# Segment sums of a state-space layer: a VectorE scan over broadcast log decays in place of matmuls

**Profiler page.** The page is one execution under the profiler, slowest core; times in us unless marked ns, Lnnn a source line. Parts: engine busy times, 40 slices in busy tenths (PEclk is TensorE's granted clock), DMA queues, the critical chain, the costliest instruction groups (busy, mean ns, idle before and its releaser), DMA issues. The chain is left out here.

```text
span 1985.0 us, 27776 instructions
## 1 busy us (share of the span) xinstructions
PE 1822.2 (92%) x9420; PEld 1196.6 (60%) x9420; DVE 1315.0 (66%) x1731; ACT 1017.8 (51%) x1369; POOL 468.9 (24%) x338
## 2 busy tenths in 40 slices
PE   6979999999999999799999768989888989799998
PEld 5743334334433443587888546766766767588886
DVE  6868886887788688345334478777778687443443
ACT  4568886886788688232222264354353543352221
POOL 5630000000000000142011246506417236361110
PEclk9989999999999999799999888998998989899999
DMA  2110001000100100331011230010010100331110
GB/s 94 36 43 1 1 2 43 1 1 2 43 1 2 64 1 1 130 109 57 13 63 64 78 109 1 28 37 11 21 32 11 53 0 21 122 112 64 64 43 22
DMA packets 36503, 79.38 MB, mean 40 GB/s; under 512 B 3376, under 2 KB 3504, under 8 KB 36272
## 3 DMA queue, kind: packets, MB, share of 16 engines
q1 hardware_dynamic: 36400, 78.00, 11.6%
HBM read 61.21 MB, written 16.78 MB: 39 GB/s over the span
## 5 line engine op out<-in xcount | busy, mean ns | idle before, releaser
L549 ACT ACTIVATE at_probs<-at_slot 128x1024 f32<-128x1024 f32 x512 | 496.6, 1029 | 128.7 <-PE at_slot L694 125.6
L694 PE MATMUL at_slot<-at_q_stack,k_stack 128*128 128x512 f32 x1024 | 318.5, 425 | 6.1 <-ACT at_probs L549 5.0
L694 PEld LDWEIGHTS at_slot<-at_q_stack,k_stack 128*128 128x128 f32 x1024 | 168.2, 188 | 245.0 <-ACT at_probs L549 184.9
L588 DVE TENSOR_TENSOR at_sums<-at_sums,at_probs 128x2048 f32<-128x2048 f32 x128 | 295.1, 2305 | 16.7 <-ACT at_probs L549 14.6
L1098 PE MATMUL f_gu_ps<-f_u_hi,f_gu_hi 128*128 128x512 f32 x704 | 281.6, 400 | 10.4 <-issue 7.2
L1098 PE MATMUL f_gu_ps<-f_u_lo,f_gu_hi 128*128 128x512 f32 x704 | 281.4, 400 | 0.0
L705 PE MATMUL at_pv<-at_probs,v_all 128*32 128x512 f32 x2048 | 272.7, 605 | 0.1
L588 DVE TENSOR_TENSOR at_sums<-at_probs 128x2048 f32<-128x2048 f32 x64 | 146.8, 2294 | 104.5 <-ACT at_probs L549 104.5
L1026 DVE SCALAR_TENSOR_TENSOR f_h<-f_gu_ps,f_scale,f_act_g 128x512 f32<-128x512 f32 x88 | 66.0, 750 | 215.2 <-ACT f_act_g L967 215.0
L967 ACT ACTIVATE f_act_g<-f_gu_ps,f_scale 128x512 f32<-128x512 f32 x88 | 60.6, 689 | 236.4 <-PE f_gu_ps L1098 236.4
L1098 PEld LDWEIGHTS f_gu_ps<-f_u_hi,f_gu_hi 128*128 128x128 f32 x704 | 134.4, 191 | 44.0 <-issue 9.2
(11 more groups left out here) (228 smaller groups left out, 3252.4 us busy)
## 6 DMA issues: line engine op xcount, KB each, us to landing
f_stage<-w_ffn SPq DMA_DIRECT2D x22, 512.0 KB, 3.8
f_stage<-w_ffn SPq DMA_DIRECT2D x22, 256.0 KB, 4.0
qkv_x<-x SPq DMA_DIRECT2D x16, 256.0 KB, 2.6
at_y<-x SPq DMA_DIRECT2D x4, 1024.0 KB, 5.5
x_next<-x_after_attention SPq DMA_DIRECT2D x4, 1024.0 KB, 7.9
f_y<-x_after_attention SPq DMA_DIRECT2D x4, 1024.0 KB, 5.6
x_next<-x_after_ffn SPq DMA_DIRECT2D x4, 1024.0 KB, 6.8
ss_res<-x_after_ffn SPq DMA_DIRECT2D x16, 256.0 KB, 2.6
```

Source lines behind the costliest of these rows:

```text
L549: act.activation(wide, slots[i % 3][:, :, :].rearrange("p h t -> p (h t)"), ACT.Exp, scale=SCALE).then_inc(exp_done, 1)
L588: dve.tensor_tensor(acc[:, :], first, probs[:, n % RING, :], ALU.add).then_inc(dve_added, 1)
L694: last = pe.matmul(slots[i % 3][:, h, :], k_stack[:, g, s * P:(s + 1) * P], q_stack[g % 2][:, 2 * half + h, :], start=True, stop=True)
```

**Timings so far.**

| | us |
|---|---|
| median of 3 runs | 1989.6 (1985.28 to 1992.13) |
| the profiled execution, own time | 1986.7 |
| its span | 1985.0 |
| busy TensorE / VectorE / ScalarE / GpSimd | 1822.2 / 1315.0 / 1017.8 / 468.9 |

**Task.**

```python
        dt = jax.nn.softplus(dt + dt_bias)
        A = -jnp.exp(A_log)
        dA = jnp.exp(dt * A)
...
        def step(h, inp):
            x_t, B_t, C_t, dt_t, dA_t = inp
            h = h * dA_t[:, :, None, None] + (dt_t[:, :, None] * x_t)[..., None] * B_t[:, None, None, :]
            y = jnp.einsum('bhpn,bn->bhp', h, C_t)
            return (h, y)
        _, ys = jax.lax.scan(step, h0, (xs, Bs, Cs, dts, dAs))
        y = ys.transpose(1, 0, 2, 3) + D_skip[None, None, :, None] * x
        y = y.reshape(b, l, D_INNER)
        y = y * jax.nn.silu(gate)
        var = jnp.mean(y * y, axis=-1, keepdims=True)
        y = y * jax.lax.rsqrt(var + EPS) * norm_w
        return jnp.einsum('bld,do->blo', y, W_out)
```

**Change tried.** The logs of a whole block are turned once on TensorE (`turn_la`), copied out of PSUM by VectorE and stored to HBM as one row of 128 tokens for each chunk and head. From there DMA broadcasts rows of eight heads to all 128 partitions, into a ring of four parts (two chunks) that is `mix` itself. VectorE sums each half part of 512 elements in place with one scan, `state = (state + log) * after`, where the mask `after` is 0 up to and including the partition's own token and 1 behind it, so it also resets at each head. ScalarE takes exp in place, 1024 elements at a time. The spreads, the high and low parts and the segment matmuls are gone; the mask multiply takes 1024 elements instead of 512. The total decay is now two matmuls (up to, beyond) summed in PSUM instead of one with ones.

```diff
-    PART = 4
+    DT_COL = 32
+    PART = 8
     PARTS = SSM_HEADS // PART
+    RING = 4
...
+    la_dram = nc.dram_tensor("ss_la_by_head", [J, SSM_HEADS * P], F32, kind="Internal").ap()
...
-    order = [("conv", 0), ("out", -1), ("conv", 1), ("conv", 2), ("conv", 3), ("conv", 4), ("cb", 0)]
-    order += [("conv", n) for n in range(5, CONV_TILES)]
+    order = [("conv", 0), ("out", -1), ("conv", 1), ("conv", 2), ("conv", 3), ("conv", 4), ("cb", 0), ("conv", 5), ("la", 0)]
+    order += [("conv", n) for n in range(6, CONV_TILES)]
...
-        beyond_r = sb("beyond_r", [P, P], F32R)
-        ones = sb("ones", [P, P])
+        after = sb("after", [P, PART // 2, P])
...
+        la_wide = sb("la", [P, 2 * J, SSM_HEADS])
+        la = la_wide[:, 0:J]
         decay = sb("decay", [P, 3, J * SSM_HEADS])
-        spread = [sb(f"spread_{n}", [P, PART, P], F32R) for n in ("hi", "lo")]
-        la_hi = sb("la_hi", [P, J, SSM_HEADS], F32R)
-        la_lo = sb("la_lo", [P, J, SSM_HEADS], F32R)
-        mix = sb("mix", [P, SSM_HEADS, P])
+        la_rows = sb("la_rows", [J * SSM_HEADS, P])
+        mix = sb("mix", [P, RING, PART, P])
...
+                    def load_la(q):
+
+                        for p in range(PARTS):
+                            i = (PARTS * q + p) % RING
+                            sp.dma_start(mix[:, i].rearrange("p h t -> p (h t)"),
+                                         la_dram[q, p * PART * P:(p + 1) * PART * P].partition_broadcast(P)
+                                         ).then_inc(la_landed[i], 16)
+
+                    sp.wait_ge(la_rows_made, b + 1 + PRIME)
+                    sp.dma_start(la_dram.rearrange("q (h t) -> (q h) t", t=P), la_rows[:, :]).then_inc(la_stored, 16)
+                    sp.wait_ge(la_stored, 16 * (b + 1))
+                    sp.wait_ge(inside_done, J * b + PRIME)
+                    load_la(0)
+                    sp.wait_ge(w_split, len(pieces))
+                    load_la(1)
                     for q in range(J):
                         k, c = q % 2, J * b + q
+                        if q + 2 < J:
+                            sp.wait_ge(inside_done, c + 1 + PRIME)
+                            load_la(q + 2)
...
+                pool.affine_select(out=after[:, :, :], in_=after[:, :, :], compare_op=ALU.is_ge, fill=0.0, base=-1,
+                                   pattern=[[0, PART // 2], [1, P]], channel_multiplier=-1).then_inc(masks_made, 1)
...
-                    pool.wait_ge(la_made, b + 1)
                     for q in range(J):
                         c = J * b + q
-                        for p in range(PARTS):
-
-                            i = PARTS * q + p
-                            pool.wait_ge(seg_done, J * PARTS * b + i + PRIME)
-
-                            for dst, log in list(zip(spread, (la_hi, la_lo)))[q == 0:]:
-                                last = pool.tensor_tensor(
-                                    dst[:, :, :], upto[:, :].unsqueeze(1).to_broadcast([P, PART, P]),
-                                    log[:, q, p * PART:(p + 1) * PART].bitcast(F32).unsqueeze(2).to_broadcast(
-                                        [P, PART, P]), ALU.mult)
-                            last.then_inc(spread_made, 1)
...
                         for p in range(PARTS):
-                            i = PARTS * q + p
-                            act.wait_ge(seg_done, J * PARTS * b + i + 1 + PRIME)
-                            if p == 0:
-                                act.wait_ge(w_split, len(pieces))
-                                act.wait_ge(inside_done, J * b + q + PRIME)
-                            act.activation(mix[:, p * PART:(p + 1) * PART, :].rearrange("p h t -> p (h t)"),
-                                           seg[(i + 1) % 2][:, :], ACT.Exp).then_inc(seg_exp, 1)
-                            if p == 1 and q == 0:
-                                act.wait_ge(sums_done, b + 1)
-                                act.wait_ge(state_made, J * b + PRIME)
-                                act.wait_ge(across_read, J * b + PRIME)
-                                act.wait_ge(tail_made, J * b + PRIME)
-                                act.activation(decay[:, :, :].rearrange("p a n -> p (a n)"),
-                                               proj[at["decay", 0] % 2][:, 0:3 * J * SSM_HEADS], ACT.Exp).then_inc(decay_made, 1)
-                                act.wait_ge(decay_made, b + 1 + PRIME)
-                                for g in range(GROUPS):
-                                    rows = slice(32 * g, 32 * g + 32)
-                                    heads = decay[rows, 2, :].rearrange("p (q g h) -> p q g h", q=J, g=GROUPS)
-                                    last = act.activation(state_decay[rows, :, :], heads[:, :, g, :], ACT.Copy)
-                                last.then_inc(state_decay_made, 1)
-                            elif p == 1:
-                                square_y(b, q - 1)
-                                open_gate(b, q)
-                                turn_y(b, q - 1)
+                            i = (PARTS * q + p) % RING
+                            act.wait_ge(summed, J * PARTS * b + PARTS * q + p + 1)
+                            wide = mix[:, i].rearrange("p h t -> p (h t)")
+                            act.activation(wide, wide, ACT.Exp).then_inc(seg_exp, 1)
+                        if q == 0:
+                            act.wait_ge(sums_done, b + 1 + PRIME)
+                            act.wait_ge(state_made, J * b + PRIME)
+                            act.wait_ge(across_read, J * b + PRIME)
+                            act.wait_ge(tail_made, J * b + PRIME)
+                            act.activation(decay[:, :, :].rearrange("p a n -> p (a n)"),
+                                           proj[at["decay", 0] % 2][:, 0:3 * J * SSM_HEADS], ACT.Exp).then_inc(decay_made, 1)
+                            act.wait_ge(decay_made, b + 1 + PRIME)
+                            for g in range(GROUPS):
+                                rows = slice(32 * g, 32 * g + 32)
+                                heads = decay[rows, 2, :].rearrange("p (q g h) -> p q g h", q=J, g=GROUPS)
+                                last = act.activation(state_decay[rows, :, :], heads[:, :, g, :], ACT.Copy)
+                            last.then_inc(state_decay_made, 1)
+                        else:
+                            square_y(b, q - 1)
+                            open_gate(b, q)
+                            turn_y(b, q - 1)
...
-                def spread_high(b, p):
-
-                    if p:
-                        dve.wait_ge(seg_done, J * PARTS * b + p + PRIME)
-                    else:
-                        dve.wait_ge(la_made, b + 1)
-                    dve.tensor_tensor(
-                        spread[0][:, :, :], upto[:, :].unsqueeze(1).to_broadcast([P, PART, P]),
-                        la_hi[:, 0, p * PART:(p + 1) * PART].bitcast(F32).unsqueeze(2).to_broadcast([P, PART, P]),
-                        ALU.mult).then_inc(high_spread, 1)
+                                      ALU.max).then_inc(la_made, 1)
+
+                def rows_la(b):
+
+                    dve.wait_ge(la_turned, b + 1 + PRIME)
+                    dve.tensor_copy(la_rows[:, :], proj[at["la", 0] % 2][0:J * SSM_HEADS, 0:P]).then_inc(la_rows_made, 1)
+
+                def sum_logs(b, q, p):
+
+                    i = (PARTS * q + p) % RING
+                    dve.wait_ge(la_landed[i], 16 * (J * PARTS // RING * b + (PARTS * q + p) // RING + 1))
+                    wide = mix[:, i].rearrange("p h t -> p (h t)")
+                    for k in range(2):
+                        half = wide[:, k * BLOCK:(k + 1) * BLOCK]
+                        last = dve.tensor_tensor_scan(half, half, after[:, :, :].rearrange("p h t -> p (h t)"), 0.0,
+                                                      ALU.add, ALU.mult)
+                    last.then_inc(summed, 1)
 
...
                 def chunk(b, q):
                     c = J * b + q
                     if q == 0:
-                        spread_high(b, 1)
                         dve.wait_ge(tok_stored, CONV_TILES * (b + 1) + PRIME)
...
-                    if q == 0:
-                        spread_high(b, 2)
-                        spread_high(b, 3)
...
                     for p in range(PARTS):
                         dve.wait_ge(seg_exp, PARTS * c + p + 1 + PRIME)
-                        part = mix[:, p * PART:(p + 1) * PART, :]
+                        part = mix[:, (PARTS * q + p) % RING]
                         dve.tensor_tensor(part, part, cb[:, q, :].unsqueeze(1).to_broadcast([P, PART, P]),
                                           ALU.mult).then_inc(mix_made, 1)
-                        if p == 1 and q:
+                        if p == 0 and q:
                             y_low(b, q - 1)
+                    if q < J - 1:
+                        sum_logs(b, q + 1, 0)
...
```

(126 more changed lines are left out.)

**Predicted.** The prediction took TensorE and VectorE together to bound the state-space stage. With +25 us of work and -40 us of waits, VectorE's path became about 15 us shorter, so 1974 us; range 1942 to 2005 us.

**Effect.** The kernel now needs 1.0% less time.

The changed kernel takes 1967.4 us (median of 4 runs, 1965.8 to 1970.6), against 1988.6 for the kernel before in the same runs: a ratio of 0.9895, 95% interval 0.9873 to 0.9917, so 21 us faster. The profiled execution took 1966.9 us, its span is 1965.2 us.

The account below looks back on a forecast made before the run.

Parts of the forecast that it names:

- The price of the scans: State-space stage, VectorE: 64 added scans of 512 elements cost 43 us at 0.68 us each, 87 us at twice that.
- The relief of the mask multiplies: State-space stage, VectorE: with less GpSimd work in SBUF, mask multiplies give back about half of 55 us, 28 us.
- The two sums: State-space stage, VectorE: work changes by +1 to +45 us, some +25 in the middle; waits change by -40 us.
- The waits: State-space stage: VectorE's waits for TensorE fall by 40 us, 20.5 before adding the inside product and 20 of similar waits.
- the wait ahead of adding the inside product: State-space stage: VectorE's 20.5 us wait for TensorE before it adds the inside product nearly vanishes.
- The step that read the stage as bound by TensorE and VectorE together: State-space stage, about 540 us: TensorE busy 26.5 of 30 us, VectorE 25.1; a gain on one is limited by the other.
- The strongest way to the other side: State-space stage: scans cost 1.36 us each, collide with GpSimd, VectorE's waits stay; about 2015 us; slower by over 0.3%: 0.24.

**Why the prediction was right, and where its sum was made up otherwise.**

The prediction gave 1974 us, 1942 to 2005, and faster as the likeliest; the kernel took 1967.4 us, 21 us less than before.

**The main cause.** The change pays, scans and all, because GpSimd no longer does most of its multiplies in SBUF beside VectorE. The changed kernel with as many multiplies of the same size put back on GpSimd, for nobody to read, took 2003.2 us, 36 us more, and the gain was gone; VectorE, with the same instructions, was then busy 39.5 us longer (1328.9 to 1368.4), so the time went into the slowing itself. With the segment matmuls put back instead, the changed kernel took 1974.0 us, 7 more, and two thirds of the gain stayed. The kernel before with nothing taken out but GpSimd's spreads took 1960.3 us, 28 us less than before, with all segment matmuls running. In that kernel the matmuls weigh more: without the segment matmuls alone it took 1965.1 us, 23 less, and without both 1954.5 us, 34 less.

The slowing can be read off one stretch of the changed kernel's timeline, where GpSimd's two remaining products meet VectorE's work (start, length, engine line operation, xcount). VectorE:

```profile
1342.90 2.31 DVE L1749 TENSOR_TENSOR_SCAN ss_mix<-ss_mix,ss_after 128x512 f32<-128x512 f32 x2
1345.13 2.86 DVE L1768 TENSOR_TENSOR ss_dtx<-ss_x_tok,ss_dt 128x1024 f32<-128x1024 f32 x1
1347.92 2.35 DVE L1777 TENSOR_TENSOR ss_mix<-ss_mix,ss_cb 128x1024 f32<-128x1024 f32 x2
1350.19 4.03 DVE L1749 TENSOR_TENSOR_SCAN ss_mix<-ss_mix,ss_after 128x512 f32<-128x512 f32 x2
1354.14 3.13 DVE L1790 SCALAR_TENSOR_TENSOR ss_y<-ss_across,ss_decay,ss_y 128x64 f32<-128x64 f32 x16
```

GpSimd in the same stretch:

```profile
1344.58 2.34 POOL L1485 TENSOR_TENSOR ss_y<-ss_x_tok,ss_heads 128x1024 f32<-128x1024 f32 x1 [48.22 <-ACT ss_x_tok L1562]
1349.09 2.94 POOL L1492 TENSOR_TENSOR ss_tail_x<-ss_dtx,ss_decay 128x1024 f32<-128x1024 f32 x1 [2.17 <-ACT ss_decay L1620]
```

`dtx` takes 2.86 us beside the first product and 1.22 us in the next chunk, alone; two scans take 4.03 us beside the second product and 2.31 us alone. The Trainium skill, GPSIMD Engine Reference, section "Specifications", says that GpSimd's way into SBUF is shared with VectorE and that VectorE's instructions with two SBUF inputs contend for it. By that rule, the traces agree: the gate multiply, with both inputs in SBUF, has a mean of 1371 ns in the kernel before, 1226 without the spreads and 1668 with multiplies put back into the changed kernel, while the addition of the inside product, with one input in PSUM, stays at 1211 to 1219 ns in the same three.

The lengths in this stretch look like waiting rather than like sharing. `dtx` ends at 1347.99, about its own length alone after GpSimd's first product ends at 1346.92. The second mask multiply begins at 1349.05, just before GpSimd's second product, and is not slowed (1.21 us); it is that product that stretches, to 2.94 us where its fastest takes 1.90. The first of the two scans behind it takes 2.92 us and ends at 1353.11, again about its own length after the product's end at 1352.03, and the second takes 1.19. So whichever of the two engines begins second seems to wait for the other to end; that is a reading of this stretch, not tried by itself.

**The price of the scans**, put between 43 and 87 us, came out at its upper end: 87.7 us busy, 1.20 us for one in the median and 1.42 in the mean, since some run beside GpSimd. The Trainium skill, DVE: opcode table, instruction layouts, handler registers and perf-mode slots, section "Datapath and trigger behaviour", says that this scan runs at half throughput. The rows agree: a multiply of 512 elements takes 0.68 us at best and one of 1024 takes 1.22, so 512 elements more cost 0.54 us; twice that plus the remaining 0.14 is 1.22, and the scan's median is 1.20.

**The relief of the mask multiplies**, put at half of the possible 55 us, 28, was mis-sized: it is 98.7 - 52.0 = 47 us. Of that, the kernel before without spreads shows 27.5 (98.7 to 71.2). Twice as wide an instruction gives some 4.5 more, by the fastest ones (1.21 us for 1024 elements, 2 x 0.676 for twice 512). The rest came with the new order, which no run here parted.

**The two sums.** The middle of the prediction came out by luck. The scans cost some 22 us more of VectorE's time than its middle of about 65, and the mask multiplies gave 19 more than its 28: 87.7 - 46.7 - 14.4 (VectorE's spreads) is +26.6 where it had +25. In the stage VectorE's work grew by less, 11.7 us, as other instructions got shorter too, above all the decay of `state` (10.5 to 6.5 us), the first tap of the convolution (24.7 to 21.6) and the gate multiply (21.9 to 19.6). The waits were to shrink by 40 us; VectorE's idle time fell by 36.4. But the wait ahead of adding the inside product, which was nearly to vanish, only fell from 20.5 to 11.2 us. The waits ahead of `dtx` (11.8 us), the mask multiply (5.5) and VectorE's spreads (4.2) went entirely, and the wait for the lines of the convolution grew from 35.5 to 46.9. So the stage is 24.7 us shorter, where the forecast had 15. The profiled executions differ by 5 us less, since attention began 4.2 us later in the trace of the changed kernel; that start varies from 120.5 to 126.4 us over all kernels tried, and why is open.

**What bounds the stage.** The step that read the stage as bound by TensorE and VectorE together held, but not as an average. Without the scans the kernel took 1933.2 us: only 34 of their 87.7 us came off, and by the traces of the stage only 24. In the third of the four blocks, the two middle chunks that hold scans are as long without them: chunk 1 took 20.2 us both times, chunk 2 18.3 and 17.9. VectorE then waits instead, 31.5 us for the inside product (11.2 with the scans) and 33.9 us for the output projection (16.2). My reading of the program's order is a loop that has slack on VectorE: inside product, gate, transposes, high and low half of `y`, projection, next inside product. Chunk 0 has no projection behind it, and there the scans show: 17.0 us with them, 11.2 without. No run tried this reading.

**The ledger**, by medians: before 1988.6; neither spreads nor segment matmuls 1954.5; the changed kernel without its scans 1933.2; with them 1967.4. Removal gave 34 us, the ring, the wide instructions and VectorE's vanished spreads 21 (5.5 of it is a wait that the edit itself had added to the run of 1954.5), and the scans took 34 back. By the length of the stage in the four traces, 578.2, 548.5, 529.1 and 553.5 us, it is 30, 19 and 24, so the terms are known only within 10 us.

**Not additive.** In the kernel before, the spreads were worth 28 us alone and 11 once the segment matmuls were gone (1965.1 to 1954.5), the matmuls 23 us alone and 6 once the spreads were gone (1960.3 to 1954.5). Spreads and matmuls waited for each other, 14.4 us on TensorE's side and 78.1 us on GpSimd's for the high parts alone; my reading is that taking either away lets the other off. How the 23 us split between TensorE's time and GpSimd's was not tried.

**The strongest way to the other side**, 2015 us, took scans of about 1.36 us that collide with GpSimd, and VectorE's waits staying. The first came (1.42 us in the mean), the second did not: the waits fell. Near that time the kernel came only with GpSimd's load put back, 2003.2 us.

**What to carry to other kernels.**

When an engine that looks idle (here GpSimd, 24% busy) slows the one on the path, its instructions are paid for in the other's durations: compare the minimum and the mean of one instruction shape, look up what ran beside the slow ones, and count that before the work that the change is named for. Two costs that wait for each other are not to be added; take each away alone and both together. New work on an engine cost next to nothing in the chunks where that engine would otherwise have waited, and most of its length in the one where it would not, so price it by the chunk and not by the stage. One trace can differ from the median of its kernel by as much as the effect: here a stage measured between the same two instructions gave 24 us where the medians gave 34.

**What the runs showed of the hardware.**

- A VectorE multiply of 128x1024 with both inputs in SBUF takes 1.22 us alone and 2.86 beside a GpSimd product of 2.34 us. An addition of the same size with one input in PSUM took 1.21 us alone and 1.21 in the midst of a row of GpSimd multiplies (at 1506.16 us of the kernel with them put back).
- GpSimd is slowed as well: its product of 128x1024 takes 1.90 us at best and 2.94 when it begins beside a multiply of VectorE.
- A scan along 512 elements takes 1.20 us in the median where a multiply takes 0.68 at best; with GpSimd's multiplies put back, 1.81 in the mean.
- A load that broadcasts 4 KB rows from HBM to all 128 partitions, 512 KB in all, lands in 4.8 us; the stage's DMA share rose from 0.10 to 0.20 with 32 of them, and no scan waited for one.
